# Expert results weighed and added to token rows by indirect transfers, with a last stage that loads plain tiles

**Profiler page.** How to read it: one execution, slowest core, us unless ns; L and a number is a source line. 1 busy time by engine, 2 the same in 40 slices (tenths; PEclk the granted TensorE clock), 3 DMA queues, 4 the chain that set the end, 5 groups by cost and what they waited for, 6 DMA issues and landing times. The chain is left out here.

```text
span 1556.8 us, 30254 instructions
## 1 busy us (share of the span) xinstructions
PE 1181.1 (76%) x6192; PEld 956.0 (61%) x6193; DVE 998.2 (64%) x2854; ACT 497.6 (32%) x1969; POOL 707.7 (45%) x782
## 2 busy tenths in 40 slices
PE   5995566989888887766675399999992699999600
PEld 4664344666666665544453388888881699999500
DVE  6565345878877776755666468999965244444367
ACT  2552221333232232222221455565531122323200
POOL 1002666556666566666610256767663011111363
PEclk9997577999999999978988699999995799999855
DMA  5143565777777777766656843343413972222254
GB/s 186 45 92 100 111 186 169 235 228 237 236 225 232 222 223 217 220 191 205 207 161 158 258 137 117 134 148 129 143 62 101 343 257 71 71 70 71 67 163 142
DMA packets 219210, 255.68 MB, mean 164 GB/s; under 512 B 57205, under 2 KB 193016, under 8 KB 215640
## 3 DMA queue, kind: packets, MB, share of 16 engines
q1 hardware_dynamic: 177464, 140.79, 28.6%
q0 software_dynamic: 30992, 103.79, 22.6%
q10 hardware_dynamic: 10640, 9.86, 2.1%
HBM read 139.69 MB, written 114.67 MB: 163 GB/s over the span
## 5 line engine op out<-in xcount | busy, mean ns | idle before, releaser
L740 POOL DMA_INDIRECT rows<-node_rows,srcT x391 | 404.7, 1035 | 236.5 <-issue 117.8
L1053 PE MATMUL pO<-rows,pw 128*128 x1184 | 348.5, 422 | 56.8 <-DVE acc L836 37.3
L836 DVE SCALAR_TENSOR_TENSOR acc<-acc,rsc,pO 128x257 f32<-128x257 f32 x592 | 281.8, 476 | 114.2 <-PE pO L1053 53.8
L1053 PEld LDWEIGHTS pO<-rows,pw 128*128 128x128 f32 x1184 | 220.7, 206 | 115.3 <-issue 89.5
L1413 PE MATMUL pW_<-W_again,aT 128*128 128x256 f32 x800 | 181.6, 380 | 0.9 <-DVE res L1481 0.8
L1413 PEld LDWEIGHTS pW_<-W_again,aT 128*128 128x128 f32 x800 | 148.5, 191 | 20.0 <-DVE res L1481 1.7
L1859 POOL DMA_DIRECT2D ys_rows<-ye x64 | 34.7, 542 | 236.7 <-DVE ye L1810 232.7
L1775 PEld LDWEIGHTS pHe<-xeT,w1e 128*128 128x128 f32 x1024 | 127.5, 196 | 12.7 <-DVE w1e L1800 9.5
L1775 PE MATMUL pHe<-xeT,w1e 128*128 128x128 f32 x1024 | 128.3, 280 | 8.8 <-DVE xeT L1793 8.8
L1749 ACT ACTIVATE hT<-pHe,b 128x128 f32<-128x128 f32 x256 | 73.2, 368 | 191.4 <-PE pHe L1775 188.8
L1784 PE MATMUL pYe<-w,hT 128*128 x512 | 122.5, 383 | 1.0 <-issue 0.9
(11 more groups left out here) (332 smaller groups left out, 1941.9 us busy)
## 6 DMA issues: line engine op xcount, KB each, us to landing
agg_rows<-acc SPq DMA_DIRECT2D x296, 256.0 KB
w<-in_ffn_w SPq DMA_DIRECT2D x32, 512.0 KB, 5.7
xe<-xs_rows ACTq DMA_DIRECT2D x64, 128.0 KB, 2.0
ys_rows<-ye POOLq DMA_DIRECT2D x64, 128.0 KB, 2.0
rows<-node_rows,srcT POOLq DMA_INDIRECT x391
node_rows<-xna SPq DMA_DIRECT2D x25, 136.0 KB
xna<-in_x SPq DMA_DIRECT2D x5, 640.0 KB, 11.8
mix_rows<-hx SPq DMA_DIRECT2D x25, 128.0 KB
```

The costliest lines, as they stand in the source:

```text
L740: pool.indirect_dma_start(rows[:, k % RING, :], None, node_rows[:, :], at_row(srcT[:, k:k + 1])).then_inc(s_rows[k % len(s_rows)], 16)
L836: dve.scalar_tensor_tensor(out=acc[:, k % VA, s % HG, 0:D + 1], in0=before, scalar=rsc[:, g % V2, s:s + 1], in1=pO[n % PB][:, 0:D + 1], op ...
L1053: pe.matmul(pO[n % PB][:, 0:D + 1], pw[:, s // HG, s % HG, :], rows[:, ds(at[s % 4], 1), 0:D + 1].rearrange("p c f -> p (c f)"), start=Tru ...
```

**Timings so far.**

| What | Value |
|---|---|
| Time, median of 3 runs | 1476.74 us (1468.5 to 1477.26) |
| Span of the profiled execution | 1556.8 us |
| TensorE busy | 1181.1 us (76%) |
| VectorE busy | 998.2 us (64%) |
| GpSimd busy | 707.7 us (45%) |
| ScalarE busy | 497.6 us (32%) |
| Packets of the software queue, share of 16 DMA engines | 22.6% |

**Reference program.**

```python
gate_logits = x @ gate_w + gate_b
topk_vals, topk_idx = jax.lax.top_k(gate_logits, K)          # K = 2 of E = 16
topk_w = jax.nn.softmax(topk_vals, axis=-1)
h = jax.nn.relu(jnp.einsum('bsh,ehf->bsef', x, w1) + b1)
expert_out = jnp.einsum('bsef,efh->bseh', h, w2) + b2
sel = jnp.take_along_axis(expert_out, topk_idx[:, :, :, None], axis=2)
moe = jnp.sum(topk_w[..., None] * sel, axis=2)
y = x + moe
mu = jnp.mean(y, axis=-1, keepdims=True)
var = jnp.var(y, axis=-1, keepdims=True)
return (y - mu) / jnp.sqrt(var + EPS) * gamma + beta
# caller: x = x + _L0_ffn_ref(_layernorm(x), ...)
```

**Modification.** Each row written to `xs_rows` grows from 256 to 260 words: the row, the number of its token, the two gate values, and a code of its first expert. In the expert stage GpSimd copies these four words of a loaded tile aside, ScalarE and VectorE work out the row's weight from them, ScalarE scales the result, and GpSimd adds the 128 scaled rows to their token rows in `v_rows` by one indirect transfer that accumulates. Since two tiles can hold the same token, each such transfer waits until the one before has landed. The node stage puts y into `v_rows` as the starting value; x plus beta stays on chip. The slot and weight arithmetic of the prologue goes. The ending stage loads 25 plain tiles of `v_rows`, in groups of five, and finishes them without gathers.

```diff
 # node stage
+  pool.tensor_copy(ysc[:, c, D:D + 1].bitcast(U32), col(tok, t))
-  act.activation(tile(picks, t, 0, REC), pick[:, c, :], ACT.Copy)
+  act.activation(ysc[:, c, D + 1:XW], pick[:, c, 2 * E + 2:REC], ACT.Copy)
-  sp.dma_start(row(x2_rows, t), xo[:, c, :])
+  sp.dma_start(row(v_rows, t), tile(y_all, t, 0, D))
 # prologue
-  line.do(dve.tensor_tensor(T[:, :, :, :], picks[...], te[...], ALU.mult))
-  line.do(dve.tensor_reduce(sy[:, :, :], T[:, :, :, :], AX.X, ALU.add))
...
-  line.do(dve.tensor_tensor(wts[:, 1, :], wts[:, 0, :], m[:, 0, :], ALU.mult))
+  line.do(dve.tensor_scalar(e_code[:, :], tv[:, 0, :], -1.0, float(E), ALU.mult, ALU.add))
 # expert stage, ScalarE
+  wait(act, tail_in, j - S3)
   act.dma_start(xe[:, c % S3, :], xs_rows[ds(first, P), :]).then_inc(s_xe[c % S3], 16)
+  def second_share(j, c, r):
+      wait(act, tail_in, j)
+      wait(act, wt_in, j - TS)
+      act.activation(wt[:, c, 0:1], tail[:, c, 1:2], ACT.Exp, scale=-1.0, bias=tail[:, c, 2:3]).then_inc(share_ex.sem, 1)
+  def weighted(j, c, r):
+      wait(act, ye_sb, j)
+      wait(act, wt_in, j)
+      act.wait_ge(s_ye[c % 2], nth(c, r, 2) * 16)
+      act.activation(yw[:, c % 2, :], ye[:, c % 2, :], ACT.Copy, scale=wt[:, c, 3:4]).then_inc(yw_in.sem, 1)
-  pipeline(act, TILES, [(0, load), (2, relu)], U, S3)
+  pipeline(act, TILES, [(0, load), (2, second_share), (2, relu), (3, weighted)], U, S3)
 # expert stage, VectorE
-  dve.wait_ge(s_ye[c % 2], nth(c, r, 2) * 16)
+  wait(dve, yw_in, j - 2)
   dve.tensor_tensor(ye[:, c % 2, :], pY[c % 2][:, 0:D], b2[...], ALU.add)
+  share_sum: tensor_scalar, own_share: scalar_tensor_tensor, share_inverse: reciprocal, weight: tensor_tensor (128x1 each)
-  pipeline(dve, TILES, [(1, copy_x), (0, take_w1), (3, add_b2)], U, S3)
+  pipeline(dve, TILES, [(2, share_sum), (2, own_share), (1, copy_x), (2, share_inverse), (0, take_w1), (2, weight), (3, add_b2)], U, S3)
 # expert stage, GpSimd
-  wait(pool, ye_sb, j)
-  pool.dma_start(row(ys_rows, j), ye[:, c % 2, :]).then_inc(s_ye[c % 2], 16)
+  def keep_tail(j, c, r):
+      pool.wait_ge(s_xe[c % S3], (nth(c, r, S3) + 1) * 16)
+      wait(pool, wt_in, j - TS)
+      pool.tensor_copy(tail[:, c, :].bitcast(U32), xe[:, c % S3, D:XW].bitcast(U32)).then_inc(tail_in.sem, 1)
+  def add_to_token(j, c, r):
+      pool.wait_ge(s_ye[(c + 1) % 2], nth(c + 1, r, 2) * 16)
+      wait(pool, yw_in, j)
+      pool.indirect_dma_start(v_rows[:, :], at_row(tail[:, c, 0:1].bitcast(U32)), yw[:, c % 2, :], None, compute_op=ALU.add).then_inc(s_ye[c % 2], 16)
+  pipeline(pool, TILES, [(1, keep_tail), (3, add_to_token)], U, S3)
 # ending stage
-  pool.indirect_dma_start(g[:, t % VU, k, :], None, ys_rows[:, :], at_row(slot[:, k, t:t + 1]))     # twice a tile
-  dve.scalar_tensor_tensor(out=v[:, c, :], in0=g[:, c, k, :], scalar=w, in1=v[:, c, :] if k else tile(y_all, t, 0, D), ...)   # twice a tile
+  sp.dma_start(v[:, t, :], row(v_rows, t)).then_inc(s_v[t // VG], 16)
+  dve.bn_stats(sf[:, t, 0:6], v[:, t, :]); dve.bn_aggr(sf[:, t, 6:8], sf[:, t, 0:6])
+  act.activation(sf[:, g * VG:(g + 1) * VG, 7], sf[:, g * VG:(g + 1) * VG, 7], ACT.Sqrt, bias=eps[:, 0:1])   # five tiles at once
+  dve.scalar_tensor_tensor(out=o[:, t, :], in0=v[:, t, :], scalar=sf[:, t, 6:7], in1=gb[:, :], op0=ALU.subtract, op1=ALU.mult)
+  dve.scalar_tensor_tensor(out=o[:, t, :], in0=o[:, t, :], scalar=sf[:, t, 7:8], in1=tile(x2, t, 0, D), op0=ALU.mult, op1=ALU.add)
+  sp.dma_start(row(out, t), o[:, t, :]).then_inc(s_out, 16)
```

More of the change, by code:

```diff
@@ L51 @@
 PART = NP + P
-REC = 2 * E + 4
+REC = 2 * E + 5
+XW = D + 4
+SPARE = E * PART
 LN_EPS, RMS_EPS, ATT_EPS = 1e-5, 1e-6, 1e-6
@@ L197, in build @@
         is_node, spare_row = cst[:, o + G + 1:o + G + 2], cst[:, o + G + 2:o + G + 4]
+        tok_no = cst[:, o + G + 4:o + G + 5 + NT]
         eps = sb("eps", [P, 3])
@@ L200, in build @@
         last_step = sb("last_step", [P, 2], U32)
-        picks = sb("picks", [P, NT, REC])
+        tok = sb("tok", [P, NT + 1], U32)
         used = sb("used", [P, E])
-        slot = sb("slot", [P, 2, NT], U32)
-        wts = sb("wts", [P, 2, NT])
+        e_code = sb("e_code", [P, TILES])
         expert_of = sb("expert_of", [1, TILES], I32)
         row_of = sb("row_of", [1, TILES], I32)
-        both_y = sb("qT_y", [P, NT * D])
-        qT = both_y.rearrange("p (k n) -> p k n", k=KD)
-        y_all = both_y.rearrange("p (t f) -> p t f", f=D)
+        qT_x2 = sb("qT_x2", [P, NT * D])
+        qT = qT_x2.rearrange("p (k n) -> p k n", k=KD)
+        x2 = qT_x2.rearrange("p (t f) -> p t f", f=D)
         node_ctx = ExitStack()
@@ L1180, in build @@
             lr = sb("lr", [P, 2], U32, ctx)
-            T = sb("T", [P, NT, 2, E], ctx=ctx)
-            sy = sb("sy", [P, NT, 2], ctx=ctx)
             ti = sb("ti", [P, E], I32, ctx)
-            tj = sb("tj", [1, 2, TILES, E], ctx=ctx)
-            tv = sb("tv", [1, 4, TILES], ctx=ctx)
-            jn = sb("jn", [1, TILES], ctx=ctx)
+            tj = sb("tj", [P, 2, TILES, E], ctx=ctx)
+            tv = sb("tv", [P, 4, TILES], ctx=ctx)
+            jn = sb("jn", [P, TILES], ctx=ctx)
             free_row = sb("free_row", [1, E], I32, ctx)
-            zero = sb("zero", [P, D], ctx=ctx)
-            m = sb("m", [P, 2, NT], ctx=ctx)
+            fill_row = sb("fill_row", [P, XW], ctx=ctx)
             te = sb("te", [P, 3, E], ctx=ctx)
-            a_rt, m_in, free_in, zero_in = sem("a_rt"), sem("m_in"), sem("free_in"), sem("zero_in")
+            free_in, zero_in = sem("free_in"), sem("zero_in")
             cleared = sem("b2_in")
@@ L1199, in build @@
             xg = sb("xg", [P, 2, D], ctx=ctx)
-            xo = sb("xo", [P, 2, D], ctx=ctx)
             lgt = sb("lgt", [P, 2, 2, E], ctx=ctx)
             tk = sb("tk", [P, 2, 2, E], ctx=ctx)
-            last = sb("last_equal", [P, 2, 2], ctx=ctx)
+            last = sb("last_equal", [P, 2], ctx=ctx)
             both = sb("both", [P, 2, E], ctx=ctx)
@@ L1225, in build @@
             picked, rank_ps, placed, pick_kept, y_moved = Count(sem("picked"), 10), Count(sem("rank_ps")), Count(sem("placed"), 5), Count(sem("pick_kept")), Count(sem("y_moved"))
-            lg_ps, lg_in, xg_in, xo_in, y_kept = (Count(sem(n)) for n in ("lg_ps", "lg_in", "xg_in", "xo_in", "y_kept"))
+            lg_ps, lg_in, xg_in, xo_in, y_kept, tok_in = (Count(sem(n)) for n in ("lg_ps", "lg_in", "xg_in", "xo_in", "y_kept", "tok_in"))
             def norm_counts(name):
@@ L1234, in clear @@
             def clear(eng, half):
-                eng.wait_ge(zero_in, 1)
+                eng.wait_ge(zero_in, 3)
                 eng.wait_ge(free_in, 1)
@@ L1239, in clear @@
                     first = eng.value_load(free_row[0:1, e:e + 1], min_val=0, max_val=E * PART - P)
-                    eng.dma_start(xs_rows[ds(first, P), :], zero[:, :]).then_inc(s_scat[0] if half == 2 else cleared, 16)
+                    eng.dma_start(xs_rows[ds(first, P), :], fill_row[:, :]).then_inc(s_scat[0] if half == 2 else cleared, 16)
             with nc.Block() as block:
@@ L1255, in _ @@
                     sp.dma_start(gtb[:, :], a["ffn_gate_b"].partition_broadcast(P)).then_inc(consts.sem, 16)
-                    sp.dma_start(jn[:, :], a["tile_no"][:, :]).then_inc(consts.sem, 16)
+                    sp.dma_start(jn[:, :], a["tile_no"][0, :].partition_broadcast(P)).then_inc(consts.sem, 16)
                     def store(t, c, r):
-                        wait(sp, xo_in, t)
-                        sp.dma_start(row(x2_rows, t), xo[:, c, :]).then_inc(s_xo[c], 16)
+                        wait(sp, y_kept, t)
+                        sp.dma_start(row(v_rows, t), tile(y_all, t, 0, D)).then_inc(s_xo[c], 16)
                     def load_x(t, c, r):
@@ L1268, in _ @@
                     clear(sp, 0)
+                    sp.dma_start(xs_rows[SPARE:SPARE + P, :], fill_row[:, :]).then_inc(cleared, 16)
+                    sp.dma_start(v_rows[NP:NP + P, :], fill_row[:, 0:D]).then_inc(cleared, 16)
                     for c in range(2):
                         sp.wait_ge(s_xo[c], 16 * len(range(c, NT, 2)))
-                    sp.wait_ge(cleared, 16 * (E - len(range(2, E, 3))))
+                    sp.wait_ge(cleared, 16 * (E - len(range(2, E, 3)) + 2))
                 @block.gpsimd
                 def _(pool):
-                    pool.memset(zero[:, :], 0.0).then_inc(zero_in, 1)
+                    pool.memset(fill_row[:, 0:D], 0.0).then_inc(zero_in, 1)
+                    pool.memset(fill_row[:, D + 1:XW], 0.0).then_inc(zero_in, 1)
+                    pool.tensor_copy(fill_row[:, D:D + 1].bitcast(U32), tok[:, NT:NT + 1]).then_inc(zero_in, 1)
                     for j in range(2):
@@ L1308, in with_beta, with with_token @@
                     def with_beta(t, c, r):
-                        wait(pool, y_sum, t)
+                        wait(pool, y_out, t)
+                        pool.tensor_tensor(tile(x2, t, 0, D), tile(x2, t, 0, D), betb[:, :], ALU.add).then_inc(xo_in.sem, 1)
```

(157 more changed lines are left out.)

35 lines of the change are left out of this document (14 added, 21 removed).

**Predicted.** TensorE's 3.73 us per tile paced the expert stage, with serial additions expected to exceed it at about 4.2 us; the ending stage followed. Sum: 1476.7 - 43 - 3 + 30 = about 1461 us, range 1428 to 1535 us.

**Outcome.** Change in run time: +4.8%.

The kernel became slower: 1543.2 us (median of 4, 1539.1 to 1553.8) against 1476.3 us before, 67 us more by these medians. The ratio on record, which is not their quotient, is 1.048 (95% interval 1.0445 to 1.0516). The forecast was 1461 us.

What follows compares the result with a forecast made beforehand.

Steps and rivals of the forecast that it cites:

- The small share operations and the extra ScalarE pass hide: Expert stage: the operations that work out a row's weight and scale the row add no time.
- The serial additions: Expert stage: each waits for the last landing, about 4.2 us per tile, 0.47 us over TensorE's pace, 30 us for 64.
- The part of the price that came from rows: Expert stage, serial additions: a plain indirect transfer would repeat every 3.3 us, 0.45 us under TensorE's 3.73.
- The part without a row: Expert stage, serial additions: reading the destination adds an estimated 0.9 us per transfer, which no profile row prices.
- a rival: Expert stage: destination reads cost 2 us, additions repeat every 5.3 us, costing 100 us; kernel near 1531 us; slower by over 1% 0.35.
- The ending stage: After the last expert store: without 50 gathers and 50 weighted additions it takes 47 us instead of 90, 43 us saved.
- The prologue: Ahead of the expert stage: losing the slot and weight arithmetic saves about 3 us.
- The node stage: Node stage: it keeps its time, no term in the sum.

**Why the prediction was wrong.**

The kernel was forecast to go from 1476.7 to 1461 us and went to 1543.2 us. That is above the range, which ended at 1535 us. The main cause is the expert stage: it grew from 265.0 to 371.2 us, 106 us, where the forecast had 30. Its tiles come every 5.31 us in the middle and no longer every 3.75, which makes 75 us over 48 tiles; the first eight cost 18 us more and the last seven 10. ScalarE and VectorE, which wait for each other once per tile, set this pace.

**"The small share operations and the extra ScalarE pass hide" is the step that failed.** The forecast put these operations, which work out a row's weight and scale the row, at nothing. Their busy time is small (0.15 to 0.30 us for each small one, 0.51 us for the pass), but they tie two engines that work in program order. ScalarE takes a tile's exponential after it has scaled an older tile; VectorE waits for that exponential at the head of its turn (one pass of its loop), ahead of the copy that TensorE needs, and adds b2 at the end of the turn; ScalarE's next scaling waits for that addition. This round trip sets the pace: VectorE waited 98 us for ScalarE and ScalarE 82 us for VectorE in 245 us of the stage. Most of it is not the operations themselves: of the chain of waits in these 245 us, register loads are 17.5% (VectorE's, of the expert's number) and 9.1% (ScalarE's, of the tile's first row), issue is 33.7%, and the exponential 5.7%. With VectorE's four share operations moved one turn later, nothing else changed, the kernel took 1515.0 us, 28 us less. With that order kept and the additions freed from one another, odd tiles going into a second tensor, it took 1536.4 us and the tile stayed at 5.35 us, so the serial additions were not what set the pace.

**The serial additions, forecast at 4.2 us per tile and 30 us in all,** each waiting until the one before has landed, were the right mechanism with too small a price, and were hidden behind the first bound. With VectorE's share operations moved a turn later, a tile took 4.72 us, 0.97 us over the 3.75 of before, where 0.47 was forecast. The part of the price that came from rows was right: 3.3 us was forecast for a plain indirect transfer in series, and with the additions replaced by plain indirect stores (the shares again a turn later) the last three of them, each released by the one before, came 3.24 to 3.26 us apart. The part without a row was too small: additions released by the one before came 4.6 us apart (median; 4.50 to 4.79), so accumulating cost some 1.4 us and not the 0.9 put down for reading the destination. Of that, 1.2 us is the later landing (3.8 against 2.6 us from the start of the issue). That this series bound the tile at 4.72 us is shown by two runs: with the plain stores the tile fell to 4.06 us, and with the additions in two tensors and the shares a turn later, where an addition's issue was no shorter (1.80 us), to 4.04 us.

Loosening both the order and the series brought 1474.9 us, 68 us under the changed kernel, where the two alone brought 28 and 7: with two bounds in a row, taking away the looser one shows little until the tighter one is gone. That kernel leaves the odd tiles' share out of the output, so adding it in is not in this time. Even so it only equals the kernel before: the 35 us saved behind the last transfer are spent on the first eight tiles (13 us), the 48 in the middle (14 us), and the start and the last tiles (6 us).

The Trainium skill's page "DMA: Bandwidth & Descriptors", section "Rules for kernel authors", says that an accumulating transfer reads its destination and writes it later with nothing holding the bytes between, and to wait for the earlier one's semaphore. The changed kernel orders its additions in this way. No run here tried them unordered on one tensor.

**The weight loads.** The forecast named a rival: reading the destination costs 2 us beside the weight loads, an addition repeats every 5.3 us over the whole stage, and the kernel ends near 1531 us. Late landings are real but confined to the start: from 1155 to 1210 us additions landed after 5.7 us (median, up to 7.2), and the first eight tiles took 50.3 us instead of 32.0, 18 of the 106 us. They are not a price of accumulating, though: in the kernel before, plain stores landed there after 5.3 us (median, up to 6.7), but none of them waited for the one before. With the shares a turn later and the additions in two tensors the first eight tiles still took 45.3 us, so the series is only part of it; the rest of the start was not taken apart. That the rival's 5.3 us came out for the whole stage is a coincidence, as the tile stayed at 5.35 us with the additions freed from one another.

**The ending stage went as forecast.** From the start of the last transfer of results to the end it took 41.8 us (1542.6 - 1500.83), where 47 was forecast: 8.6 us until VectorE started, where 6 was forecast, and 30.7 us of VectorE's work, where 39 was forecast. The saving was 36 us and not 43, because in an execution at the timed pace the stage before takes 74.3 us from its first gather; the profile that the forecast used showed some 13 us more.

**The prologue saves nothing.** The slot and weight arithmetic, forecast to give 3 us, is gone from VectorE, but the expert stage starts 3.8 us later: in the changed kernel VectorE's last prologue operation starts at 1121.9 us and the first weight load at 1132.7 us. Between the end of VectorE's arithmetic and that load lie 10.6 us, and 5.5 us in the kernel before, so in the changed kernel the arithmetic does not set the start. What does was not tested.

**The node stage keeps its time,** as forecast: from its first transposition to its last scattered rows it took 311.4 us after and 310.5 us before.

Open is the rest of 0.3 us a tile (4.04 against 3.75) that remains with both bounds loosened. TensorE's matmuls are 87% of the chain of waits there (1210 to 1400 us), where before they were all of it.

**What to carry to other kernels.**

When small operations are added to engines that hand work to each other, follow one turn in program order through both queues and add the segments up: if A waits for B at the head of its turn and B waits for A at its end, the turn costs the sum of both, however small the busy shares. Place an operation whose input comes from another engine a turn later than it could run, so that its input is there. A chain of transfers each waiting for the last costs its full landing and release per step; price it from a measured landing, and expect an accumulating one to land later than a plain one (1.2 us here).

**What the runs showed of the hardware.**

An indirect addition of 128 rows of 1 KB to HBM cost more than a plain indirect store of the same rows at both ends: 1.58 against 1.19 us (medians) of issue on GpSimd, and 3.8 against 2.6 us from the start of the issue to landing. Released by the one before, additions came 4.6 us apart (median) and plain indirect stores 3.24 to 3.26 us. Beside the weight loads all of them landed late: medians of 5.7 us for the addition, 5.2 us for the plain indirect store and 5.3 us for the plain store of the kernel before, which landed after 2.0 us (median) over the whole stage.
